# Output stage in place over x1 in 20 buffers, two pairs of factor tiles, and a later wait of TensorE for the constants

## The diff under test

The results are written in place: VectorE reads x1 and writes x1's own tile, the mean is added there, and the store reads it there. F and S hold only the factors (gains), in turn; ScalarE waits for VectorE to have used the pair of two groups earlier, no longer for a store. The halves of Y become x1 buffers 19 and 20, fetched early when the last squares are done. A later fetch into a buffer waits for the store of the group that had it, and it is issued behind a store: after the store of group p, the queue waits for that of p - 3 and fetches group p + 17. Apart from this, TensorE's wait for the constants moves from ahead of its first step to step 2, where it first computes channel sums with them.

```diff
--- before.py
+++ after.py
@@ -22,9 +22,10 @@
 LAST = 8
 RESIDENT = XRING + LAST
 LOOP_END = GROUPS - RESIDENT
-EARLY = 6
+EARLY = 8
 KEPT = RESIDENT + EARLY
 BLOCKS = 16
+FETCH_LAG = 3
 GN_EPS, BN_EPS = 1e-5, 1e-3
 XSCALE = 512.0
 WSCALE = 4096.0
@@ -189,7 +190,7 @@
         s = {n: sem(n) for n in names}
         loaded = [sem(f"loaded{n}") for n in range(XRING)]
         mask_out = [sem(f"mask_out{p}") for p in range(2)]
-        out_stored = [sem(f"out_stored{n}") for n in range(4)]
+        out_stored = [sem(f"out_stored{n}") for n in range(KEPT)]
         masks_in, spread_again_in = sem("masks_in"), sem("spread_again_in")
         back_in = [sem(f"back_in{n}") for n in range(KEPT)]
 
@@ -203,9 +204,9 @@
 
         spread = wst[:, 0:BLOCKS, :].rearrange("p (v c) o -> p v c o", v=4)
 
-        def results(p):
-
-            return (F[:, :, :], S[:, :, :], Y[:, 0:TILES, :], Y[:, TILES:2 * TILES, :])[p % 4]
+        def gains(p):
+
+            return (F, S)[p % 2]
 
         def group_at(p):
 
@@ -218,7 +219,9 @@
 
             return (XN[:, :, :].rearrange("p k x -> p (k x)"), XA[:, :, :].rearrange("p k x -> p (k x)"),
                     flat(XH)[:, 0:TILES * PX], flat(XL)[:, 0:TILES * PX],
-                    Tc[:, :, :].rearrange("p k x -> p (k x)"), H[:, :, :].rearrange("p k x -> p (k x)"))[n]
+                    Tc[:, :, :].rearrange("p k x -> p (k x)"), H[:, :, :].rearrange("p k x -> p (k x)"),
+                    Y[:, 0:TILES, :].rearrange("p k x -> p (k x)"),
+                    Y[:, TILES:2 * TILES, :].rearrange("p k x -> p (k x)"))[n]
 
         def x1_flat(p):
 
@@ -417,23 +420,28 @@
 
             sp.dma_start(MA[:, :, :], mask_dram.rearrange("(s q) r x -> (q r) s x", q=BLOCKS)).then_inc(masks_in, 16)
 
+            for n in range(6, 8):
+                sp.wait_ge(s["sq_done"], NT - TILES * (7 - n))
+                fetch_early(n)
+
             def fetch_x1(p):
-                sp.wait_ge(s["t_done"], TILES * (p - KEPT + 1))
+                sp.wait_ge(out_stored[p % KEPT], 32 * (p // KEPT))
                 sp.dma_start(x1_flat(p), x1_dram[group_at(p)]).then_inc(back_in[p % KEPT], 16)
 
             def put(p):
                 sp.wait_ge(s["out0_ready"], p + 1)
                 sp.wait_ge(s["out1_ready"], p + 1)
                 for image in range(2):
-                    sp.dma_start(images_of(out_v, At(None, group_at(p)), image), results(p)[rows_of(image)])\
-                        .then_inc(out_stored[p % 4], 16)
+                    sp.dma_start(images_of(out_v, At(None, group_at(p)), image),
+                                 x1_flat(p)[rows_of(image)].rearrange("c (k x) -> c k x", k=TILES))\
+                        .then_inc(out_stored[p % KEPT], 16)
 
             for p in range(GROUPS):
-                if p + KEPT < GROUPS:
-                    fetch_x1(p + KEPT)
                 put(p)
-            for stored in out_stored:
-                sp.wait_ge(stored, 32 * (GROUPS // 4))
+                if 0 <= p - FETCH_LAG < GROUPS - KEPT:
+                    fetch_x1(p - FETCH_LAG + KEPT)
+            for n, stored in enumerate(out_stored):
+                sp.wait_ge(stored, 32 * len(range(n, GROUPS, KEPT)))
 
         @block.tensor
         def _(pe):
@@ -503,8 +511,9 @@
                                                    ident16[:, :])
             last.then_inc(s["transposed"], 1)
             pe.wait_ge(s["weights_laid"], 1)
-            pe.wait_ge(s["consts_in"], 16)
             for n in range(GROUPS + 2):
+                if n == TILES:
+                    pe.wait_ge(s["consts_in"], 16)
                 step(At(None, n))
 
 
@@ -635,16 +644,16 @@
                 for k in range(TILES):
                     n = TILES * p + k
                     act.wait_ge(s["bc2_done"], n + 1)
-                    if k == 0 and p >= 4:
-                        act.wait_ge(out_stored[p % 4], 32 * (p // 4))
-                    nc.scalar.activation(results(p)[:, k, :], conv[:, n % 3, :], ACT.Identity,
+                    if p >= 2:
+                        act.wait_ge(s["t_done"], TILES * (p - 2) + k + 1)
+                    nc.scalar.activation(gains(p)[:, k, :], conv[:, n % 3, :], ACT.Identity,
                                          scale=kept_of(g, k, coef_c), bias=kept_of(g, k, coef_a))\
                         .then_inc(s["gain_ready"], 1)
 
             def add_mean(p):
 
                 act.wait_ge(s["t_done"], TILES * (p + 1))
-                at = results(p)[:, 1, :]
+                at = x1_tile(p, 1)
                 nc.scalar.activation(at, at, ACT.Identity, bias=kept_of(At(None, group_at(p)), K_MEAN + 1))\
                     .then_inc(s["out1_ready"], 1)
 
@@ -931,11 +940,11 @@
                     dve.wait_ge(s["gain_ready"], TILES * p + k + 1)
                     if k == 0 and x1_arrived(p):
                         dve.wait_ge(back_in[p % KEPT], x1_arrived(p))
-                    at = results(p)[:, k, :]
-                    v.scalar_tensor_tensor(at, x1_tile(p, k), kept_of(g, K_MEAN + k), at, ALU.subtract, ALU.mult)\
+                    at = x1_tile(p, k)
+                    v.scalar_tensor_tensor(at, at, kept_of(g, K_MEAN + k), gains(p)[:, k, :], ALU.subtract, ALU.mult)\
                         .then_inc(s["t_done"], 1)
                 dve.wait_ge(s["t_done"], TILES * p + 1)
-                at = results(p)[:, 0, :]
+                at = x1_tile(p, 0)
                 v.tensor_scalar(at, at, kept_of(g, K_MEAN), None, ALU.add).then_inc(s["out0_ready"], 1)
 
             for p in range(GROUPS):
```

## What the kernel has to compute

```python
# layer 0: a 3x3 convolution to 3 x 64 channels gives gates; a recurrence over the 64 steps of each sequence
y = conv3x3(_gn(x), conv_w) + conv_b
f_gate, i_gate, h_tilde = split(y, 3)
log_f = log_sigmoid(f_gate - i_gate); log_i = log_f - (f_gate - i_gate)
x1 = x + (h where h_t = f_t * h_(t-1) + i_t * g(h_tilde_t), computed with logs)
# layer 1: masked batch norm over all images
v = _gn(x1)
m = v.sum(axis=channels) != 0            # mask per pixel; n = count per image, pad = n.max() - n
mean, var = masked mean and variance per channel over all images (pixel (0,0) counted pad times more)
out = x1 + where(m, v / sqrt(var + 1e-3), v)   # pixel (0,0) set apart in images with pad > 0
```

## Baseline

| | before |
|---|---|
| median of 3 runs | 1940.58 us (1939.33 to 1941.81) |
| profiled execution, own time / span | 1941.99 / 1940.2 us |
| busy: PE, VectorE, ScalarE, GpSimd | 1715.3, 1627.7, 1208.7, 822.3 us |
| 50 to 1620 us: PE busy, granted clock, DMA | 1553.15 us, 1.00, 123 GB/s |
| 1620 to 1640 us: PE busy, granted clock, DMA | 9.53 us, 0.50, 54 GB/s |
| 1760 to 1800 us: PE, VectorE, ScalarE busy | 16.55, 25.24, 26.76 us |
| 1760 to 1800 us: DMA | share 1.02, 423 GB/s |
| 1880 to 1940 us: PE, VectorE, ScalarE busy | 27.60, 46.97, 48.94 us |
| 1880 to 1940 us: DMA | share 0.95, 291 GB/s |

### Profiler output for the unedited kernel

The page is one execution under the profiler, slowest core; times in us unless marked ns, Lnnn a source line. Parts: engine busy times, 40 slices in busy tenths (PEclk is TensorE's granted clock), DMA queues, the critical chain, the costliest instruction groups (busy, mean ns, idle before and its releaser), DMA issues.

```text
span 1940.2 us, 65708 instructions
## 1 busy us (share of the span) xinstructions
PE 1715.3 (88%) x28468; PEld 838.8 (43%) x28468; DVE 1627.7 (84%) x2759; ACT 1208.7 (62%) x1220; POOL 822.3 (42%) x535
## 2 busy tenths in 40 slices
PE   4999999999999999999999999999999993343444
PEld 2555555555555555555555555555555551000000
DVE  5788888888988988898889888989989876666667
ACT  3566666666666666666666666666666654666677
POOL 3555555555555555555555555555555541000000
PEclk9999999999999999999999999999999995555555
DMA  8354444444444444444444444445333215999999
GB/s 175 89 133 132 133 132 132 132 132 132 132 121 130 128 129 128 127 132 132 132 132 131 131 128 130 130 129 126 90 89 89 57 67 175 407 424 423 423 360 299
DMA packets 100245, 317.96 MB, mean 164 GB/s; under 512 B 11104, under 2 KB 45024, under 8 KB 86688
## 3 DMA queue, kind: packets, MB, share of 16 engines
q1 hardware_dynamic: 100000, 314.13, 53.5%
HBM read 191.92 MB, written 122.16 MB: 162 GB/s over the span
## 4 chain that ended last, share of the span: by engine, by line
PE 81%; DMA 11%; ACT 4%; SPq 1%; DVE 1%; issue 1%; POOL 0%; ACTq 0%; POOLq 0%; DVEq 0%
PE conv L457 78%; DMA out_dram<-Y 5%; PE sums L472 3%; DMA out_dram<-S 3%; DMA out_dram<-F 2%; ACT Y L640 1%; DMA staying<-in_table 1%; ACT S L640 1%; SPq L428 1%; DVE Y L935 0%; ACT Y L648 0%; ACT S L648 0%; ACT F L640 0%; DMA MB<-mask_dram 0%; ACT F L648 0%
## 5 line engine op out<-in xcount | busy, mean ns | idle before, releaser
L457 PE MATMUL conv<-XH,wst 64*64 64x496 f16 (+3 forms) x18432 | 1059.8, 378 | 5.9 <-DMA staying<-in_table 5.9
L457 PEld LDWEIGHTS conv<-XH,wst 64*64 64x64 f16 x18432 | 536.7, 107 | 507.6 <-issue 59.5
L680 POOL TENSOR_TENSOR X<-X,H 128x1024 f32<-128x1024 f32 x128 | 360.8, 2819 | 704.9 <-DVE H L796 704.9
L457 PE MATMUL conv<-XL,wst 64*64 64x496 f16 (+3 forms) x9216 | 545.7, 378 | 0.1
L457 PEld LDWEIGHTS conv<-XL,wst 64*64 64x64 f16 x9216 | 270.7, 107 | 232.3 <-issue 2.3
L572 ACT ACTIVATE S<-conv,both 128x1024 f32<-128x1024 f32 x128 | 154.1, 1204 | 312.1 <-PE conv L457 307.4
L562 ACT ACTIVATE F<-conv,both 128x1024 f32<-128x1024 f32 x128 | 154.1, 1204 | 282.5 <-PE conv L457 282.5
L812 DVE SCALAR_TENSOR_TENSOR Y<-MB,Y 128x1024 f32<-128x1024 f16 x128 | 286.1, 2273 | 1.7 <-DMA MB<-mask_dram 1.7
L528 PE MATMUL conv<-MA,wst 32*128 32x512 f16 x256 | 131.1, 616 | 159.3 <-ACT Y L640 74.4
L671 POOL TENSOR_TENSOR XL<-XN,XH 128x1024 f16<-128x1024 f32 x128 | 260.9, 2062 | 6.9 <-ACT XH L554 6.9
L791 DVE TENSOR_TENSOR Tc<-Tc,S 128x1024 f32<-128x1024 f32 x128 | 156.8, 1225 | 91.0 <-ACT Tc L573 91.0
(11 more groups left out here) (117 smaller groups left out, 1264.7 us busy)
## 6 DMA issues: line engine op xcount, KB each, us to landing
X<-in_x SPq DMA_DIRECT2D x128, 512.0 KB, 6.4
x_dram<-X SPq DMA_DIRECT2D x52, 1024.0 KB, 5.8
X<-x_dram SPq DMA_DIRECT2D x34, 1024.0 KB, 12.6
XA<-in_x SPq DMA_DIRECT2D x128, 256.0 KB, 7.3
MB<-mask_dram SPq DMA_DIRECT2D x128, 256.0 KB, 4.0
out_dram<-Y SPq DMA_DIRECT2D x64, 512.0 KB, 8.0
out_dram<-F SPq DMA_DIRECT2D x32, 512.0 KB, 7.9
out_dram<-S SPq DMA_DIRECT2D x32, 512.0 KB, 8.0
```

The lines of the kernel that those rows point to most:

```text
L457: last = mm(square(to)[:, top:bottom, left:right], wst[rows_of(from_half), TAPS * wpart + tap, outs], source.rearrange("p (a b) -> p a b", ...
L680: nc.gpsimd.tensor_tensor(at, at, pixels(H, h), ALU.add).then_inc(s["x1_ready"], 1)
```

## On the chip

Faster: a run takes 1.1% less time than it did.

| | before | after |
|---|---|---|
| median | 1940.93 us (1939.33 to 1941.81, 4 runs) | 1919.96 us (1918.65 to 1921.71, 4 runs) |
| ratio | | 0.9893, 95% interval 0.9876 to 0.9911 |
| span of the profiled execution | 1940.2 us | 1917.5 us |
| ScalarE's first gain (start of the output stage) | 1637.37 us | 1632.51 us |
| from there to the end | 302.8 us | 285.0 us |

The kernel became 21 us faster by the medians. In the two profiled executions the output stage begins 4.9 us earlier and is 17.8 us shorter; kernels with the changed start began it at 1632.3 to 1634.5 us, so 1 to 2 us of the 4.9 differ from one such kernel to the next.

A forecast was written before the change was run, and what follows sets the result against it. The output stage was taken as DMA-bound at 423 GB/s while fetching x1, its last stores after the change as DMA-bound too; 1940.6 - 14 (output stage) - 6 (start) = about 1920 us, range 1909 to 1931.

The forecast's parts named there:

- ScalarE's own pace: Output stage before the change, stretch without fetches: a group took 14.02 / 4 = 3.5 us, 18 groups 63 us.
- two groups fetched earlier: Idle stretch before the output stage: two groups' fetches move there, leaving 44 instead of 46 pairs of 4.99 us.
- The start: Kernel start: TensorE loses 5.9 us to constants still landing; an earlier start carries through to the end, about -6 us.
- The last 17 stores: End of output stage: bound by DMA, no longer ScalarE; 3.0 us each, 51 us, between 42 and 58 us.
- The time up to the last fetch: Output stage: three stores alone, about 1644 to 1654, then 44 pairs of 4.99 us, to about 1873.
- The strongest way to a slower kernel: Output stage queue: waits for stores idle DMA engines, pairs take 5.6 us, 27 us more, about 1947; slower 0.03.

## Looking back

### Why the prediction was right, and which terms were off

The prediction said 1920 us, and 1919.96 us were measured. The direction and the mechanism hold; two terms of the sum were off by 7 to 10 us each, with opposite signs, a third by 2 to 3 us, and so the agreement to a tenth of a microsecond is luck.

**The main cause.** Before, ScalarE could make the factors of a group only when the store of four groups earlier had landed, so the engines could never be more than four groups ahead of the stores. While x1 was fetched this cost nothing, because the DMA engines were full at 423 GB/s. When the fetches ended, the stores came only as fast as ScalarE delivered, 3.5 us a group and 309 GB/s. With 20 buffers written in place the engines run ahead, and behind the fetches only stores are left, at 420 GB/s. Shown by a run: with that one wait put back into the changed kernel it took 1934.4 us instead of 1920.0, its output stage 300.1 instead of 285.0 us, and its last stretch went back to 302 GB/s, while the stretch with fetches stayed at 423 GB/s.

The prediction called the 3.5 us ScalarE's own pace, which is nearly so. Over eight groups of before's last stretch (27.66 us; busy us of PE, PEld, VectorE, ScalarE, GpSimd, then clock, DMA share, GB/s) ScalarE was busy for 26.21 us, 3.3 us a group. Most of the rest, 1.7 us, it waited for the store of four groups earlier.

```profile
1892.21:1919.87 27.66, 16.47 (x32) 2.02 (x32) 25.13 (x25) 26.21 (x25) 0.00 (x0) 0.50 0.97 304
```

**The second part of it, two groups fetched earlier,** was predicted as two pairs (a fetch and a store) fewer in the output stage. With those two fetches and their two buffers left out, the changed kernel took 1925.9 us and its output stage 5.8 us more; the 2.1 MB are 5.0 us at 423 GB/s. With 18 buffers instead of 20 it still moved 423 GB/s with fetches and 419 behind them, so between these two numbers of buffers nothing but the fetches counted. Without the engines' lead the same two fetches are worth less: the kernel held to the stores had an output stage of 300.1 us, and 303.2 us with the two fetches (and the earlier start) undone as well, 3.1 us. That fits the sum: there a pair of 4.99 us doesn't vanish but becomes a store at 3.5 us, and 2 x 1.5 us are 3.0.

**Writing in place is worth nothing in itself.** With the lead, the two fetches and the earlier start undone together, which leaves writing in place and the fetches behind the stores, the kernel took 1939.9 us, ratio to before 1.0 (0.9991 to 1.001). The gain is in what the spare buffers are used for.

**The start was put at 6 us and is worth 3 to 4.** The prediction took the whole 5.9 us that TensorE waited for the constants. But that wait had begun before another condition was fulfilled: VectorE was still copying the weights, and with the constants out of the way TensorE waited 2.56 us for that. TensorE began at 23.31 instead of 27.14 us, 3.8 us earlier. With the wait for the constants put back into the changed kernel it cost 3.0 us by the medians and 4.1 us by the spans of the profiled executions. That it carries through 1570 us of full TensorE was right: the first gain came 3.4 us later there.

**The last 17 stores, those behind the last fetch, were put at 51 us, in a range of 42 to 58, and took 43 us.** This is the step that missed by most, and the reading behind it was wrong in kind: the 309 GB/s at a DMA share of 97.8% were taken as a possible limit of stores. The share told nothing about the room left: in the changed kernel it is 1.03 at 420 GB/s, with stores alone or the fetch one store behind 1.00 at 335 and 342. The last fetch was issued at 1857.1 us and landed 17.3 us later, at 1874.4; the end came at 1917.5, 43.1 us after, where the prediction had 51 + 2.

**The time up to the last fetch was put too short by some 7 us.** It was forecast for 1873 us on the time line of before, 1867 after the shift of 6, and was 1874.4. The smaller shift is 1 us of that. A pair took 5.0 us as forecast (fetches 20 groups apart were issued at 1703.2 and 1802.7 us); what missed is the beginning. The prediction let pairs run at the full rate from 1648 us on (1654 less the shift), but from 1640 to 1660 us only 5.89 MB moved, at 295 GB/s, where 423 GB/s would have been 8.46 MB, 6.1 us more. Only stores are queued until the first fetch is issued at 1650.75 us, and the full rate is there from about 1660 us on. Altogether the stage moves 108 groups, 113.2 MB, 267.7 us at 423 GB/s, and takes 279.4 us from the first store at 1638.1 us. Of the missing 11.7 us another 3.4 lie at the end, where the queue runs empty (234 GB/s over the last 7.5 us).

**The strongest way to a slower kernel was real, but not at this setting.** It was that waiting for a recent store ahead of each fetch would slow the pairs of a store and a fetch. With the fetch one store behind instead of three the kernel took 1950.6 us, ratio to before 1.0062 (1.0039 to 1.0085), with 382 instead of 423 GB/s between 1700 and 1860 us. A fetch landed 8.5 us after its issue there (median), 17.3 us in the changed kernel, so the three-store distance is what keeps the queue long.

**What stays open** is why stores alone have no single rate. With a short queue ahead of them they moved 335 GB/s (in a kernel without the fetches of the output stage and without the additions of the mean) and 342 GB/s (with the fetch one store behind), both with all engines idle; in the changed kernel, where they come behind a long queue, 420 GB/s, also with all engines idle. So neither use of SBUF by the engines nor their pace explains it. What differs between the last two is the queue: 5.6 us from issue to landing against 10 to 13 us.

The rate of issue fits both. The sync engine's queue issued these stores without a pause. With the fetch one store behind, half a group's store (0.524 MB) was issued every 1.53 us, which is 343 GB/s, just what moved. In the changed kernel one half's issue grew from 1.15 to 1.49 us, on average 371 GB/s from 1874 to 1897 us and then 352 GB/s, less than the 420 GB/s that moved: the queue built up earlier was being emptied. The rows are the sync engine's issues (start, us, engine, line, what, how many halves), two of the changed kernel and two with the fetch one store behind:

```profile
1874.08 2.42 SPq L435 DMA_DIRECT2D out_dram<-XN  x2
...
1896.68 11.85 SPq L435 DMA_DIRECT2D out_dram<-X  x8
...
1906.28 3.10 SPq L435 DMA_DIRECT2D out_dram<-XN  x2
...
1930.75 11.99 SPq L435 DMA_DIRECT2D out_dram<-X  x8
```

But no run isolates the issue. With half of the stores issued by GpSimd they landed after 21 to 26 us and moved 373 GB/s, so a long queue alone isn't enough, or GpSimd's kind of queue (software_dynamic in the profile) is itself slower. That each of these stores reads only 64 of the 128 partitions was not varied either.

The Trainium skill, page "DMA: Bandwidth & Descriptors", section "Issuing engines are not separate DMA queues", says that transfers started by several engines run on the same 16 DMA engines and that a second issuer saves only issue time. The trace agrees on the sharing, as the two queues have 56.6% and 45.6% of the 16 engines; but here the second issuer brought 373 instead of 335 GB/s for the same stores, so the issue time that it saves was worth having, or something else was gained that this run doesn't tell. The same page of the Trainium skill, section "Where 436 GB/s comes from", has 435 GB/s as the ceiling of the DMA engines' ports into SBUF, and between HBM and SBUF lets the HBM side bind at about 358 GB/s. Here, with one core at work, the measurement decides: the 423 GB/s of every full stretch lie 3% under the first figure and above the second.

### What to carry to other kernels

Where an output stage is DMA-bound and still ends at the pace of an engine, look at what lets the engines run ahead: more buffers pay in the last stretch, where only stores are left, not in the full one. A wait's length in the trace is the most that removing it can give (here 5.9 us gave 3 to 4); look for the condition that comes next before it is put into a sum. And when a queue waits for its own stores ahead of fetches, leave several stores between, since here one instead of three cost 31 us by the medians (1950.6 against 1920.0 us).

### What the runs showed of the hardware

A DMA share near 1 is no sign of full rate: packets filled 97.8% to 102% of the engines' time at 302, 335, 342, 382 and 423 GB/s. The Trainium skill, page "Perfetto Trace Analysis", section "Identifying the Most-Contended Engine", says to judge DMA by the use of the HBM's bandwidth and not by occupancy, and these traces agree. And the same stores of 512 KB in pieces of 4 KB had no single rate: 335 to 342 GB/s at 5.6 us from issue to landing, 420 GB/s behind a queue of 10 to 13 us, 373 GB/s from two queues at 21 to 26 us.
